# Loads between the stores of ahead-made keys and values, taps scaled on ScalarE, and another order of the small-head attention steps

**Profile.** The page is one execution under the profiler, slowest core; times in us unless marked ns, Lnnn a source line. Parts: engine busy times, 40 slices in busy tenths (PEclk is TensorE's granted clock), DMA queues, the critical chain, the costliest instruction groups (busy, mean ns, idle before and its releaser), DMA issues.

```text
span 1161.0 us, 31151 instructions
## 1 busy us (share of the span) xinstructions
PE 1066.0 (92%) x10580; PEld 789.2 (68%) x10580; DVE 859.5 (74%) x2851; ACT 683.4 (59%) x1701; POOL 505.1 (44%) x622
## 2 busy tenths in 40 slices
PE   5776999999999999999899988989898999989999
PEld 3455666666666666666567766666686777768887
DVE  2365788888888888884388888998588899965553
ACT  2344777777777777766444446777455566654433
POOL 1554555555555555552154443333134566621110
PEclk8887999999999999999999999999798899999999
DMA  9322100000000000000010000111100011000000
GB/s 332 112 73 74 67 12 2 1 2 1 2 2 2 2 1 2 1 2 1 1 37 1 2 1 20 39 31 28 38 2 2 20 38 35 24 3 17 21 21 25
DMA packets 44653, 31.89 MB, mean 27 GB/s; under 512 B 28242, under 2 KB 36691, under 8 KB 44115
## 3 DMA queue, kind: packets, MB, share of 16 engines
q1 hardware_dynamic: 44498, 29.90, 8.7%
HBM read 19.24 MB, written 10.49 MB: 26 GB/s over the span
## 4 chain that ended last, share of the span: by engine, by line
PE 43%; POOL 20%; issue 16%; DVE 14%; ACT 3%; SPq 2%; DMA 1%; POOLq 0%; DVEq 0%; ACTq 0%
PE banks L853 10%; POOL E L957 5%; PE banks L865 5%; POOL hidd L767 4%; DVE E L1692 3%; PE banks L1937 3%; POOL hidc L1264 3%; PE banks L1915 3%; POOL rstd L170 3%; PE banks L1557 2%; DVE rmax L1682 2%; POOL Kd L1519 2%; DVE f_u L758 2%; POOL pack_l_att L1509 2%; DVE a_ssum L947 2%
## 5 line engine op out<-in xcount | busy, mean ns | idle before, releaser
L170 POOL TENSOR_TENSOR rstd<-var,minus_half 128x1 f32<-128x1 f32 x192 | 106.5, 555 | 202.6 <-DVE var L163 202.3
L845 PE MATMUL banks<-context,AT 128*128 128x128 f32 x1024 | 133.1, 279 | 3.0 <-ACT T L898 3.0
L845 PEld LDWEIGHTS banks<-context,AT 128*128 128x128 f32 x1024 | 125.3, 196 | 4.0 <-ACT T L898 3.2
L1635 ACT COPY PT<-banks 128x512 f32<-128x512 f32 x128 | 74.0, 578 | 80.0 <-PE banks L1570 79.9
L853 PE MATMUL banks<-B,context 128*64 128x512 f32 x512 | 120.1, 605 | 0.0
L957 POOL TENSOR_TENSOR E<-E,a_rinv 128x512 f32<-128x512 f32 x64 | 66.6, 1061 | 119.0 <-DVE a_rinv L952 119.0
L907 ACT COPY pack_l_att<-banks 128x512 f32<-128x512 f32 x128 | 75.2, 588 | 46.9 <-PE banks L853 46.9
L898 ACT COPY T<-banks 128x512 f32<-128x512 f32 x128 | 74.9, 587 | 42.5 <-PE banks L845 36.5
L767 POOL TENSOR_TENSOR hidd<-hidd,f_u 128x512 f32<-128x512 f32 x64 | 81.6, 1274 | 42.0 <-DVE f_u L758 38.0
L1682 DVE TENSOR_REDUCE rmax<-banks 128x8 f32<-128x512 f32 x128 | 82.5, 686 | 20.0 <-PE banks L1557 19.9
L1519 POOL TENSOR_TENSOR Kd<-T,pack_others 128x512 f32<-128x512 f32 x64 | 66.7, 1042 | 69.9 <-DVE rmax L1682 69.9
(11 more groups left out here) (234 smaller groups left out, 2784.8 us busy)
## 6 DMA issues: line engine op xcount, KB each, us to landing
T<-kept_keys SPq DMA_DIRECT2D x16, 256.0 KB, 2.6
pack_l_att<-kept_values SPq DMA_DIRECT2D x64, 64.0 KB, 2.5
pack_others<-in_others SPq DMA_DIRECT2D x1, 2142.5 KB, 9.2
residual<-in_x SPq DMA_DIRECT2D x8, 256.0 KB, 9.1
context<-in_ctxT SPq DMA_DIRECT2D x8, 256.0 KB, 8.6
pack_l_att<-in_l_att SPq DMA_DIRECT2D x1, 2048.0 KB, 10.3
kept_keys<-T SPq DMA_DIRECT2D x8, 256.0 KB, 3.2
kept_values<-T SPq DMA_DIRECT2D x8, 256.0 KB, 2.9
```

The lines of the kernel that those rows point to most:

```text
L170: self.nc.gpsimd.tensor_tensor(n.rstd[t % 2][:, :], n.var[t % 2][:, :], minus_half[:, :], ALU.pow).then_inc(n.rstd_done, 1)
L845: last = self.nc.tensor.matmul(self.psM[j % 2][:, h * P:(h + 1) * P], self.k["AT"][:, 4 * j + h, :], self.core.ctx(t), start=True, stop=True)
```

**Starting point.**

| quantity | value |
|---|---|
| median of 3 runs | 1161.04 us (1157.35 to 1163.4) |
| profiled execution | 1163.13 us, span 1161.0 us |
| TensorE (PE) busy | 1066.0 us, 92% |
| VectorE (DVE) busy | 859.5 us, 74% |
| ScalarE (ACT) busy | 683.4 us, 59% |
| GpSimd (POOL) busy | 505.1 us, 44% |
| first 112 us: PE / DVE / ACT / POOL busy | 74.82 / 51.28 / 38.83 / 48.15 us |
| 690 to 850 us (layer 2's attention): PE / DVE / ACT / POOL busy | 140.15 / 132.87 / 103.84 / 56.23 us |
| 895 to 1025 us (layer 3's attention): PE / DVE / ACT / POOL busy | 120.76 / 114.15 / 83.26 / 79.25 us |

**Computes.**

```python
x = x + tanh(g_xattn[0]) * L0_xattn(ln(x), ctx)      # one head, causal
x = x + tanh(g_ffn[0])   * L0_ffn(ln(x))             # quantised weights, 3-tap convolution, silu
x = x + tanh(g_xattn[1]) * L1_xattn(ln(x), ctx)      # 16 heads of 64
x = x + tanh(g_ffn[1])   * L1_ffn(ln(x))             # 8 experts, best one taken
x = x + tanh(g_xattn[2]) * L2_xattn(ln(x), ctx)      # 16 heads of 8, with biases
x = x + tanh(g_ffn[2])   * L2_ffn(ln(x))
x = x + tanh(g_xattn[3]) * L3_xattn(ln(x), ctx)      # 16 heads of 8, rotary
x = x + tanh(g_ffn[3])   * L3_ffn(ln(x))

# the two layers of small heads (q, k, v from ln(x) and the context)
scores = einsum('bhqd,bhkd->bhqk', q, k) / sqrt(8)
probs = softmax(scores, axis=-1)
out = einsum('bhqk,bhkd->bqhd', probs, v) @ Wo
```

**Patch.** Start-up: the 8 chunks are made in steps 1, 3, 4, ..., 9 in place of 1 to 8; the loads of later chunks are issued between stores. The three products that scale the convolution taps move from GpSimd in step 5 (L348) to ScalarE in step 3; the products of later weights start one step later and are spread over the step; ScalarE's first write of layer 1 waits for seven stores and not for eight. Small heads: TensorE transposes a tile's exponents one step earlier and multiplies with the values ahead of the next tile's scores; ScalarE takes the exponents in the step of the scores, after the copies; VectorE puts the layer norm's statistics between maxima and differences, and the division by the sums behind the differences. The layer's lag goes from 9 to 8 steps.

```diff
-            for j in range(3):
-                nc.gpsimd.tensor_scalar_mul(k["l0_convw"][:, j, :], k["l0_convw"][:, j, :], self.small[:, 0:1])\
-                    .then_inc(self.cw_done, 1)
+    def scale_taps(self, act):
+        act.wait_ge(self.chain, 1)
+        for j in range(3):
+            tap = self.k["l0_convw"][:, j, :]
+            self.nc.scalar.activation(tap, tap, ACT.Copy, scale=self.small[:, 0:1]).then_inc(self.cw_done, 1)
...
-    START, CHUNKS = 1, NT // XCHUNK
+    STEPS, CHUNKS = (1, 3, 4, 5, 6, 7, 8, 9), NT // XCHUNK
...
-    SUMS, LATER, SCALE, SPLIT = 2, 6, 18, 20
+    SUMS, LATER, SCALE, SPLIT = 2, 7, 18, 20
...
+    def more_weights(part, eng, g, place):
+
+        n = 3 * (g - LATER) + place
+        if 0 <= n < later.GROUPS:
+            part(eng, n)
...
         if b3 == 0:
-            act.wait_ge(ahead.stored, 64 * ahead.CHUNKS)
+            act.wait_ge(ahead.stored, 64 * (ahead.CHUNKS - 1))
...
+        if g == SUMS + 1:
+            quant.scale_taps(act)
...
     def tensor(pe, s):
         if s == 0:
             pe.wait_ge(core.filled, FILLED)
-        if live(s, 7):
-            transpose_p(pe, s - 7, (s - 7) % 2, 0)
+        if live(s, 6):
+            transpose_p(pe, s - 6, s % 2, 0)
         if live(s, 4):
             project_q(pe, s - 4, s % 2)
         x_bank_free(pe, s)
         if live(s, 3):
             S.x_transpose(pe, s - 3, k["ident"])
+        if live(s, 7):
+            out_transpose(pe, s - 7, (s - 7) % 2)
         if live(s, 8):
-            out_transpose(pe, s - 8, s % 2)
-        if live(s, 9):
-            out_project(pe, s - 9, (s - 9) % 2)
-        if live(s, 7):
-            transpose_p(pe, s - 7, (s - 7) % 2, 1)
+            out_project(pe, s - 8, s % 2)
+        if live(s, 6):
+            transpose_p(pe, s - 6, s % 2, 1)
+            values(pe, s - 6, s % 2)
         if live(s, 5):
             scores(pe, s - 5, (s - 5) % 2)
-        if live(s, 7):
-            values(pe, s - 7, (s - 7) % 2)
...
+        if live(s, 6):
+            copy_p(s - 6, s % 2, 1)
+        if live(s, 5):
+            t, p = s - 5, (s - 5) % 2
+            for hf in range(2):
+                act.wait_ge(sub_done, 2 * t + hf + 1)
+                nc.scalar.activation(E[p][:, hf, :], E[p][:, hf, :], ACT.Exp).then_inc(exp_done, 1)
...
     def vector(dve, s):
...
         if live(s, 5):
-            maxima(dve, s - 5, (s - 5) % 2)
+            maximum(dve, s - 5, (s - 5) % 2, 0)
         if live(s, 1):
             S.bn_first(dve, s - 1)
+        if live(s, 5):
+            maximum(dve, s - 5, (s - 5) % 2, 1)
+        if live(s, 1):
+            S.bn_second(dve, s - 1)
+        if live(s, 5):
+            subtract(dve, s - 5, (s - 5) % 2, 0)
+        if live(s, 1):
+            S.bn_third(dve, s - 1)
+        if live(s, 5):
+            subtract(dve, s - 5, (s - 5) % 2, 1)
+        if live(s, 6):
+            t, p = s - 6, s % 2
             dve.wait_ge(pv_done, t + 1)
...
-            for i in range(1, 5):
-                load(i)
-            sp.dma_start(k["l1_att"][:, :], w["l1_att"]).then_inc(core.a_loaded, 16)
-            for i in range(5, NT // XCHUNK):
-                load(i)
-            for t in range(-3, NT):
-                if t >= 0:
-                    first.load_beside(sp, t)
-                if t + 3 < ahead.CHUNKS:
-                    ahead.store(sp, t + 3)
-                if t == 6:
+            load(1)
+            load(2)
+            more = {2: (3, 4), 4: (5,), 6: (6,), 7: (7,)}
+            for g in range(2, NT + 5):
+                if g >= 5:
+                    first.load_beside(sp, g - 5)
+                if ahead.chunk(g, 1) is not None:
+                    ahead.store(sp, ahead.chunk(g, 1))
+                for i in more.get(g, ()):
+                    load(i)
+                if g == 5:
+                    sp.dma_start(k["l1_att"][:, :], w["l1_att"]).then_inc(core.a_loaded, 16)
+                if g == 11:
```

More of the change, by code:

```diff
@@ L337, in first @@
         nc, k, wr = self.nc, self.k, self.wr[0][:, :, :].rearrange("p a b -> p (a b)")
-        pool.wait_ge(self.chain, 2 + min(i, 2))
+        pool.wait_ge(self.chain, 2 + i)
         if i == 0:
@@ L343, in first @@
             nc.gpsimd.tensor_scalar(wr, wr, -1.0, MAGIC, ALU.max, ALU.add).then_inc(self.chain, 1)
-        elif i == 2:
+        else:
             nc.gpsimd.tensor_scalar_add(k["tern1"][:, :], wr, -MAGIC).then_inc(self.tern_done, 1)
-        else:
-            for j in range(3):
-                nc.gpsimd.tensor_scalar_mul(k["l0_convw"][:, j, :], k["l0_convw"][:, j, :], self.small[:, 0:1])\
-                    .then_inc(self.cw_done, 1)
+    def scale_taps(self, act):
[3 more added lines that the diff above has]
+            self.nc.scalar.activation(tap, tap, ACT.Copy, scale=self.small[:, 0:1]).then_inc(self.cw_done, 1)
     def second(self, dve, i):
@@ L446, in chunk @@
     def chunk(self, g, lag=0):
-        c = g - self.START - lag
-        return c if 0 <= c < self.CHUNKS else None
+        return self.STEPS.index(g - lag) if g - lag in self.STEPS else None
     def context(self, c):
@@ L1008, in tensor @@
             ahead.make_keys2(pe, c)
+        more_weights(later.multiply, pe, g, 0)
         wait_through(pe, F.n.xT_done, F, g, 3)
@@ L1035, in tensor @@
             ahead.make_values(pe, c, 1)
+        more_weights(later.multiply, pe, g, 1)
         if f3 is not None:
@@ L1065, in tensor @@
             ahead.make_keys3(pe, c)
-        for n in range(later.GROUPS):
-            if n // 3 == g - LATER:
-                later.multiply(pe, n)
+        more_weights(later.multiply, pe, g, 2)
     def scalar(act, g):
@@ L1095, in scalar @@
             ahead.copy(act, c, 1)
+        more_weights(later.copy, act, g, 0)
         if b3 is not None:
@@ L1112, in scalar @@
             ahead.copy(act, c, 2)
+        more_weights(later.copy, act, g, 1)
         if b4 is not None:
@@ L1127, in scalar @@
             F.quantise(act, f4)
-        for n in range(later.GROUPS):
-            if n // 3 == g - LATER:
-                later.copy(act, n)
+        more_weights(later.copy, act, g, 2)
+        if g == SUMS + 1:
+            quant.scale_taps(act)
         if b3 is not None:
@@ L1218, in gpsimd @@
             F.fill(pool)
-        for n in range(4):
-            if g == SUMS + 1 + min(n, 2):
+        for n in range(3):
+            if g == SUMS + 1 + n:
                 quant.first(pool, n)
@@ L1483, in small_head_attention @@
 def small_head_attention(core, k, H, name, w, rotary, gate, i, before, next_late):
-    nc, LAG, G = core.nc, 9, H.G
+    nc, LAG, G = core.nc, 8, H.G
     S = Stream(core, name, i)
@@ L1504, in gpsimd @@
             p = t % 2
-            if t >= 1:
-                pool.wait_ge(max_done, 2 * t - 1)
             if rotary:
@@ L1513, in gpsimd @@
                 nc.gpsimd.tensor_tensor(Q[p][:, :], qs[p][:, 0, :], qs[p][:, 1, :], ALU.add).then_inc(q_ready, 1)
+            if t >= 1:
+                pool.wait_ge(max_done, 2 * t - 1)
             if t % XCHUNK == 0:
@@ L1532, in x_bank_free @@
             pe.wait_ge(core.xT_done, B + own + after)
-        if s - 8 >= 1:
-            pe.wait_ge(oT_done, min(s - 8, NT))
+        if s - 7 >= 1:
+            pe.wait_ge(oT_done, min(s - 7, NT))
     def project_q(pe, t, p):
@@ L1636, in copy_p @@
                 .then_inc(pt_copied, 1)
-        if live(s, 7):
-            copy_p(s - 7, (s - 7) % 2, 0)
+        if live(s, 6):
+            copy_p(s - 6, s % 2, 0)
         if live(s, 4):
@@ L1651, in scalar @@
                                      scale=8.0 ** -0.5).then_inc(q_ready, 1)
[L1652 to L1656, removed]
         if live(s, 7):
-            copy_p(s - 7, (s - 7) % 2, 1)
-        if live(s, 8):
-            act.wait_ge(otr_done, s - 7)
+            act.wait_ge(otr_done, s - 6)
         if live(s, 3):
@@ L1666, in scalar @@
             nc.scalar.copy(xT[p][:, :], psX[:, 0:P]).then_inc(core.xT_done, 1)
-        if live(s, 8):
-            t, p = s - 8, s % 2
+        if live(s, 7):
+            t, p = s - 7, (s - 7) % 2
             if t >= 2:
@@ new lines, in scalar, with maximum @@
+        if live(s, 5):
[3 more added lines that the diff above has]
+                nc.scalar.activation(E[p][:, hf, :], E[p][:, hf, :], ACT.Exp).then_inc(exp_done, 1)
+    def maximum(dve, t, p, hf):
+        dve.wait_ge(s_done, 2 * t + hf + 1)
+        if hf == 0 and t >= 2:
+            dve.wait_ge(sub_done, 2 * t - 2)
+        nc.vector.tensor_reduce(rmax[p][:, 8 * hf:8 * hf + 8].rearrange("p (g j) -> p g j", g=2),
+                                psS[hf].rearrange("p g (j k) -> p g j k", k=SEQ), AX.X, ALU.max)\
+            .then_inc(max_done, 1)
@@ new lines, in subtract @@
+    def subtract(dve, t, p, hf):
+        dve.wait_ge(max_done, 2 * t + hf + 1)
+        if hf == 0 and t >= 2:
+            dve.wait_ge(ptr_done, 2 * t - 2)
+        most = rmax[p][:, 8 * hf:8 * hf + 8].rearrange("p (g j) -> p g j", g=2)
```

(21 more changed lines are left out.)

**Predicted.** The prediction took the start-up and the serial wait in 64 small-head steps as deciding: 1161 + 175 for the longer steps - 10 for the start-up, about 1326 us, 8 in 10 between 1280 and 1380.

**Outcome.** The edit cost 24.8% of the run time.

The changed kernel takes 1447.88 us (1445.97 to 1448.02), the kernel before 1159.95 us: 1.248 times as long, 95% interval 1.244 to 1.251. The profiled execution has a span of 1446.2 us beside 1161.0 us.

The account below looks back on a forecast made before the run.

Parts of the forecast that it names:

- serial sum of about 7.2 us: Small-head step: TensorE waits for maxima, first difference and first exponent; 6.85 us, with statistics and a last hop about 7.2.
- the predicted 175 us for the loop: Small-head layers: 58 of 64 steps, with no neighbouring layer's matmuls to fill the wait, each grow by 3.02 us.
- transpositions to scores: TensorE in a small-head step, first transposition to scores: old step without 0.91 us, 3.25 us, plus about 0.2 us.
- the last term: TensorE's clock: more idle time may lower it and lengthen the matmul part; no size was given.
- the lost step of slack: Small-head steps: exponents were transposed two steps after their scores; the change removes that slack, so TensorE must wait.
- The start-up's 10 us: Start-up: the taps' 4.65 us leave GpSimd on the chain and the store wait, longest 6.25 us, shortens; 10 us off.
- The rival outcome: Whole kernel: exponents' latency hidden, 0.4 us off each of 64 steps, start gives 12 us; near 1123 us; faster 0.06.
- the shorter VectorE loop: VectorE in small-head steps, normalisation after the differences: takes 0.4 us off each of 64 steps if exponents' latency is hidden.

**Why the prediction was right on the wait and wrong on the time.**

The main cause of the measured outcome: in the changed order nearly every one of the 64 small-head steps is one serial loop, in which TensorE computes a tile's scores last and can only go on when that tile's maxima, first difference and first exponent are done. The wait of 2.94 us a step, and the half clock that follows it, make nearly all of the 288 us. With matmuls that nobody reads laid into the gap of 54 of the steps, the clock stayed near full there and the kernel took 1343.48 us instead of 1447.88 us: at least 104 us belong to the clock. The 187 us that remain above the changed start-up alone (1156.77 us) are the longer loop but for some 10 us, an estimate from the first steps of each layer, which were not filled and took 7.6 to 9.5 us instead of 6.98 us.

- That the step becomes a serial sum of about 7.2 us was right. With the clock kept up the step measured 6.98 us, against some 4.12 us before, and TensorE waited in 62 steps where 58 were reckoned with; the predicted 175 us for the loop stand beside the 187 us. (One term, transpositions to scores, was put at 3.25 us where its rows give 3.27 us; nothing hangs on it.)
- The step that failed is the last term: that more idle time may lower the clock, lengthening the matmul part, was said, but entered the sum as nothing and widened the range only to 1380 us. It measured at least 104 us. After the wait the granted clock was 0.50 (1.2 GHz) step after step, so that four transpositions spanned 1.11 us and not 0.66 us, and the step came to 8.0 to 9.5 us. The prediction took the matmul durations from a step of the kernel before, in a stretch with the clock at 0.94, and kept them for a step in which the engine would stand still for three of seven microseconds. The profile before had a hint: in its first 112 us, with TensorE busy for 74.82 us, the granted clock was 0.85.
- The Trainium skill, page "TensorE: Matmul & The Clock Gate", section "What's actually happening", says that the default state of the clock is throttled and that activity releases it, with 1.2 and 2.4 GHz as its two states. This trace agrees: 0.50 in the windows after the wait, 1.00 from 720 to 880 us of the kernel whose gaps were filled.
- That the lost step of slack is the cause was only part of the truth. With that step put back alone the kernel still took 1395.84 us; with exponents and division moved back too, 1271.71 us. More than one of the moves closes a loop of its own: values ahead of scores as the only move in the small heads 1301.52 us, VectorE's new order as the only move 1218.89 us. With the scores ahead of the values but the rest of the change kept, the kernel took 1318.87 us. The costs don't add (145 and 62 us over the start-up alone, for the two single moves): in the timeline of the changed kernel TensorE waits for the exponents, and the other loops close inside that wait. What the early transposition costs with everything else as before was not measured.
- The start-up's 10 us were too much. The products that scale the convolution taps did leave GpSimd, the longest store wait fell from 6.25 to 3.63 us, and the small heads' first scores came 6.0 us earlier; but with the start-up alone changed the time was 0.9989 of before, interval 0.9969 to 1.0008. The store waits on the chain did not become shorter in sum (12.52 us for four, 11.70 us for three before), and the trace before is of one of that kernel's longest executions (1163.13 us), so part of the 6.0 us may be the spread between executions; this was not tried.
- The rival outcome, 1123 us if something hid the exponents' latency and the shorter VectorE loop paid, never came about: nothing hid it, VectorE's busy time stayed (859.5 to 863.8 us), and the division that was put at its list's end is needed by TensorE ahead of the next scores. VectorE's new order as the only move in the small heads made the step 5.10 us.

**What to carry to other kernels.**

In a loop over in-order engines, the question for each move is not how long the instruction is but what now stands ahead of it in the next engine's list: put the producer of a long round trip (the scores) before independent work of the same engine, and let its consumers come a step later on every engine, not on one. When a change makes TensorE wait in every step, price the step twice, with the matmul durations of a stretch at full clock and of one at half, and let the range reach from one to the other: the half clock came with a wait of 2.94 us in each step here, and the clock stayed at 0.95 with one of 1.46 us. A gap that cannot be closed can be tested cheaply: matmuls that nobody reads, short enough to fit, tell wait and clock apart.

**What the runs showed of the hardware that was not expected.**

A matmul engine that does more can end sooner: 12 added matmuls in each of 54 steps took 104 us off. The granted clock did not follow the busy share: with one step of slack put back TensorE was busy for 189.17 of 240 us at a clock of 0.50 throughout, waiting 1.74 us for the division in a step; with VectorE's order alone it was busy for 95.51 of 130 us at 0.95, waiting 1.46 us for it in a step. Busy time at half clock is itself longer (1.11 us beside 0.66 us for four transpositions), so a high busy share in such a stretch does not show that the engine is loaded. And an fp32 matmul of the identity with itself left two matmul records each (24 for 12), where a transposition leaves one.
